# Code-book loop on pairs of banks with the inner bias as contracted rows; attention masks on GpSimd

**Profile.** How to read it: one execution, slowest core, us unless ns; L and a number is a source line. 1 busy time by engine, 2 the same in 40 slices (tenths; PEclk the granted TensorE clock), 3 DMA queues, 4 the chain that set the end, 5 groups by cost and what they waited for, 6 DMA issues and landing times. The chain is left out here.

```text
span 3378.4 us, 38788 instructions
## 1 busy us (share of the span) xinstructions
PE 2420.1 (72%) x12612; PEld 1466.9 (43%) x12652; DVE 2345.2 (69%) x5884; ACT 1603.0 (47%) x2966; POOL 832.0 (25%) x414
## 2 busy tenths in 40 slices
PE   5869985889898876699931112788889767774457
PEld 4646652334343334399721111322222456664435
DVE  5763343999999996111378996688888699998521
ACT  3221214666665742011117773687788455555211
POOL 2000001767676761467300000000000011111032
PEclk9969996899999987799955555899999888887578
DMA  1230001111111100611100000334435300000221
GB/s 54 36 115 1 1 30 53 51 50 50 51 50 51 50 0 1 182 35 40 64 0 0 0 1 12 116 133 136 150 131 189 96 1 1 1 1 1 104 99 56
DMA packets 81798, 185.30 MB, mean 55 GB/s; under 512 B 35197, under 2 KB 52827, under 8 KB 76251
## 3 DMA queue, kind: packets, MB, share of 16 engines
q1 hardware_dynamic: 75452, 170.56, 14.9%
q0 software_dynamic: 6144, 12.25, 1.2%
HBM read 165.91 MB, written 24.77 MB: 56 GB/s over the span
## 5 line engine op out<-in xcount | busy, mean ns | idle before, releaser
L2109 POOL TENSOR_TENSOR mam_st<-mam_du,mam_b_rows 128x1536 f32<-128x1536 f32 x128 | 439.5, 3441 | 172.9 <-PE mam_ysum L2178 172.3
L2339 DVE TENSOR_TENSOR_SCAN mam_st<-mam_da,mam_st 128x512 f32<-128x512 f32 x384 | 441.0, 1204 | 35.9 <-ACT mam_da L2279 18.2
L2178 PE MATMUL mam_ysum<-mam_st,held_ident 128*128 128x512 f32 x768 | 389.6, 647 | 2.2 <-DVE mam_st L2345 2.2
L1745 ACT ACTIVATE cod_hp<-cod_up,cod_b 128x512 f32<-128x512 f32 x512 | 317.0, 704 | 84.2 <-PE cod_up L1606 84.0
L2279 ACT ACTIVATE mam_da<-mam_delta,mamw_decay 128x508 f32<-128x508 f32 x384 | 254.2, 683 | 185.8 <-DVE mam_st L2339 151.2
L2460 POOL TENSOR_TENSOR att_probs<-att_se,att_neg 128x1536 f32<-128x1536 f32 x16 | 55.1, 3441 | 937.6 <-DVE att_neg L2665 937.6
L2345 DVE TENSOR_TENSOR mam_st<-mam_st,mam_c_ps 128x1536 f32<-128x1536 f32 x128 | 224.4, 1753 | 17.0 <-PE mam_c_ps L2173 13.6
L2178 PEld LDWEIGHTS mam_ysum<-mam_st,held_ident 128*128 128x128 f32 x768 | 158.7, 207 | 166.9 <-issue 159.7
L558 DVE SCALAR_TENSOR_TENSOR held_h<-x_dn,held_gate,held_h 128x192 f32<-128x192 f32 x256 | 89.1, 410 | 183.5 <-PE x_dn L525 181.8
L2665 DVE MATCH_REPLACE8 att_neg<-att_top,att_neg 128x128 f32<-128x128 f32 x768 | 201.1, 275 | 0.7 <-issue 0.6
L1887 DVE TENSOR_TENSOR cod_hp<-cod_hp,cod_gate 128x512 f32<-128x512 f32 x256 | 163.1, 676 | 46.8 <-ACT cod_hp L1745 46.3
(11 more groups left out here) (543 smaller groups left out, 5339.2 us busy)
## 6 DMA issues: line engine op xcount, KB each, us to landing
cod_wide_gates<-gate_scratch SPq DMA_DIRECT2D x128, 512.0 KB, 3.8
mam_b_rows<-b_scratch SPq DMA_DIRECT2D x32, 1024.0 KB, 8.1
slot_scratch<-in_slot_fresh SPq DMA_DIRECT2D x2, 3860.0 KB
sw_w<-in_L_w SPq DMA_DIRECT2D x1, 6144.0 KB, 18.6
gr_w<-in_L_w SPq DMA_DIRECT2D x1, 5376.0 KB, 43.5
gr_w<-in_L_w SPq DMA_DIRECT2D x1, 4608.0 KB
sw_w<-in_L_w SPq DMA_DIRECT2D x1, 4608.0 KB, 31.9
gr_rows<-slot_scratch SPq DMA_DIRECT2D x40, 96.5 KB, 1.9
```

Of the source, the lines that this page charges most:

```text
L1745: nc.scalar.activation(hp[step % HOLD][:, j, :], up[u % BANKS][:], ACT.Gelu_apprx_tanh, bias=b1[:, sub * HT + f:sub * HT + f + 1]).then_in ...
L2109: nc.gpsimd.tensor_tensor(st[it % N_ST][:], du[r % 2][:], along(b_rows[:, p % RING, n % PIECE, :], 1, [P, MC, MT]), ALU.mult)\
L2178: last = nc.tensor.matmul(ysum[:, c, :], m.ident[:], st[it % N_ST][:, c, :], start=False, stop=(it % DS == DS - 1))
L2339: nc.vector.tensor_tensor_scan(fs, fa, fs, 0.0, ALU.mult, ALU.add).then_inc(scanned, 1)
```

**Starting point.**

- time, median of 3: 3378.95 us (3373.64 to 3380.23)
- profiled execution: 3380.26 us, span 3378.4 us
- granted TensorE clock, mean: 0.839 of full speed
- code-book loop, first to last GELU: 2173.3 to 2631.7 us
- in it, VectorE / ScalarE busy, 2286 to 2400 us: 95.92 / 87.45 of 114 us
- attention searches, first to last MAX8: 2678.2 to 3109.3 us
- in it, VectorE / ScalarE busy, 2705 to 3113 us: 391.82 / 221.25 of 408 us
- ScalarE, PSUM to SBUF, 128x512 f32 (L1737): 595 ns
- ScalarE, PSUM to SBUF, 128x1536 f32 (L2578): 1432 ns
- VectorE TENSOR_TENSOR, 128x512 f32 (L1887): 676 to 682 ns

**Task.**

```python
# code-book stage: S=8 spaces, R=16, M=64 codes, K=4 chosen, H=32 inner, 2048 tokens
z = jnp.einsum('nd,sdr->nsr', xf, P)
scores = jnp.einsum('nsr,smr->nsm', z, C)
topv, topi = jax.lax.top_k(scores, K)
w = jax.nn.softmax(topv, axis=-1)
h = jax.nn.gelu(jnp.einsum('nsr,nskrh->nskh', z, W1g) + b1g)     # W1g, b1g: rows of W1, b1 chosen by topi
yl = jnp.einsum('nskh,nskhr->nskr', h, W2g) + b2g
comb = jnp.einsum('nskr,nsk->nsr', yl, w)
out = jax.nn.gelu(comb.reshape(n, S * R) @ G1 + g1b) @ G2 + g2b
```

**Patch.** In the code-book stage the bias is split into three bfloat16 parts, which go through a scratch tensor in DRAM into three more rows of the weights `w1r` (96 rows become 99), and the same three rows of `zr` are set to 1.0 by GpSimd at the start. The four PSUM banks of the up product become two tiles of two banks, with one GELU without bias per tile; the two near gates become one tile with one multiply. The order of the matmuls in a step becomes: up pair 0, both gates, up pair 1, then the contraction of the step before. In the attention stage the mask becomes two `tensor_scalar` and one `tensor_tensor` on GpSimd, VectorE keeps one reduction, now after the second round of the search and negating by itself, the reciprocal is one round later, and ScalarE does its exponentials after the copies of the sequence before and its scaling last.

```diff
+KB = KR + NPART
+N_GATED = 3
...
-        b1 = s.sb("b1", [P, SS * HT])
+        b1 = s.sb("b1", [SS * HT, P])
+        b1_part = [s.sb(f"b1_part{i}", [SS * HT, P], BF16) for i in range(NPART)]
...
-        w1r = s.sb("w1r", [KR, SS, SM * SH], BF16)
-        zr = [s.sb(f"zr{i}", [KR, SS, GT], BF16) for i in range(2)]
+        w1r = s.sb("w1r", [KB, SS, SM * SH], BF16)
+        zr = [s.sb(f"zr{i}", [KB, SS, GT], BF16) for i in range(2)]
...
-        up = [s.psum(f"up{i}", [P, 512]) for i in range(BANKS)]
-        gate = [s.psum(f"gate{i}", [P, 512]) for i in range(GBANKS)]
+        up = [s.psum(f"up{i}", [P, 2, 512]) for i in range(2)]
+        gate = s.psum("gate", [P, QP, 512])
...
+            sp.wait_ge(b1_split, NPART)
+            for p in range(NPART):
+                sp.dma_start(m.b1_scratch[p], b1_part[p][:]).then_inc(b1_out, 16)
+            sp.wait_ge(b1_out, 16 * NPART)
+            sp.dma_start(w1r[KR:KB].rearrange("o s c -> o (s c)"),
+                         m.b1_scratch.rearrange("n r p -> n (r p)")).then_inc(b1_rows, 16)
...
+            for i in range(2):
+                nc.gpsimd.memset(zr[i][KR:KB, :, :], 1.0).then_inc(ones_set, 1)
...
+            def pair(g, k, h):                      # TensorE
+                step = g * STEPS + k
+                if step:
+                    pe.wait_ge(h_ready, 2 * step + h - 1)
+                for i in range(2):
+                    j = 2 * h + i
+                    sub, f = QS * (k // HT) + j, code_of(k, j)
+                    last = nc.tensor.matmul(up[h][:, i, :], w1r[:, sub, f * P:(f + 1) * P], zr[g % 2][:, sub, :],
+                                            start=True, stop=True)
+                last.then_inc(up_ready, 1)
+
+            def gates(g, k):
+                step = g * STEPS + k
+                if step:
+                    pe.wait_ge(gated, N_GATED * (step - 1) + 1)
...
-                    for j in range(QS):
-                        unit(g, k, j)
+                    pair(g, k, 0)
+                    gates(g, k)
+                    pair(g, k, 1)
                     if g + k:
                         down(g * STEPS + k - 1)
...
-                nc.scalar.activation(hp[step % HOLD][:, j, :], up[u % BANKS][:], ACT.Gelu_apprx_tanh,
-                                     bias=b1[:, sub * HT + f:sub * HT + f + 1]).then_inc(h_ready, 1)
+                nc.scalar.activation(hp[step % HOLD][:, 2 * h:2 * h + 2, :], up[h][:], ACT.Gelu_apprx_tanh)\
+                    .then_inc(h_ready, 1)
...
+            def near_gates(g, k):                   # VectorE
+                step = g * STEPS + k
+                v.wait_ge(h_ready, 2 * step + 1)
+                v.wait_ge(gate_ready, step + 1)
+                at = hp[step % HOLD][:, 0:QP, :]
+                nc.vector.tensor_tensor(at, at, gate[:], ALU.mult).then_inc(gated, 1)
+
+            def far_gates(g, k):
+                step = g * STEPS + k
+                v.wait_ge(h_ready, 2 * step + 2)
+                v.wait_ge(gates_in[step % GRING], 16 * (step // GRING + 1))
+                for j in range(QD):
+                    at = hp[step % HOLD][:, QP + j, :]
+                    nc.vector.tensor_tensor(at, at, wide_gates[:, step % GRING, j, :], ALU.mult).then_inc(gated, 1)
...
+            v.wait_ge(b1_in, 16)
+            nc.vector.tensor_copy(b1_part[0][:], b1[:]).then_inc(b1_split, 1)
...
             def logits(b):                          # attention, GpSimd
...
+            def bar(b):
+                x, cut = probs[b % 2][:], neg[b % NRING][:]
+                pool.wait_ge(plain, b + 1)
+                c.step(nc.gpsimd.tensor_scalar(cut, cut, -BAR, -BIG, ALU.min, ALU.max))
+                c.step(nc.gpsimd.tensor_scalar(cut, cut, BAR, 1.1, ALU.add, ALU.mult))
+                nc.gpsimd.tensor_tensor(x, x, cut, ALU.add).then_inc(barred, 1)
...
             for b in range(NB + 1):                 # attention, ScalarE
-                if b < NB:
-                    exponents(b)
                 if b + 2 < NB:
                     keep_dots(b + 2)
                 if b:
                     keep_turned(b - 1)
                     keep_mixed(b - 1)
                 if b < NB:
-                    normalise(b)
+                    exponents(b)
                 if b:
                     keep_row(b - 1)
                 if b + 3 < NB:
                     keep_qkv(b + 3)
+                if b < NB:
+                    normalise(b)
...
-            def mask(b):                            # attention, VectorE
-                v.wait_ge(summed, b + 1)
-                x, low = probs[b % 2][:], down[b % 2][:]
-                c.step(nc.vector.scalar_tensor_tensor(x, neg[b % NRING][:], BAR, x, ALU.add, ALU.min))
-                c.step(nc.vector.tensor_reduce(low, x, AX.X, ALU.max))
-                nc.vector.tensor_scalar(low, low, -1.0, None, ALU.mult).then_inc(lifted, 1)
+            def highest(b):
+                v.wait_ge(barred, b + 1)
+                nc.vector.tensor_reduce(down[b % 2][:], probs[b % 2][:], AX.X, ALU.max, negate=True).then_inc(lifted, 1)
...
-                    if b and r == ROUNDS // 2:
+                    if b and r == ROUNDS - 1:
                         invert(b - 1)
...
-                        if b and r == 0:
-                            mask(b - 1)
+                        if b and r == 1:
+                            highest(b - 1)
```

More of the change, by code:

```diff
@@ L1369 @@
 NBLK = SM // EB
-BANKS = 4
-GBANKS = 2
 HOLD = 3
@@ L1460, in codes_stage @@
                    for i in range(NPART)]
-        up = [s.psum(f"up{i}", [P, 512]) for i in range(BANKS)]
-        gate = [s.psum(f"gate{i}", [P, 512]) for i in range(GBANKS)]
+        up = [s.psum(f"up{i}", [P, 2, 512]) for i in range(2)]
+        gate = s.psum("gate", [P, QP, 512])
         comb = s.psum("comb", [P, 512])
         misc = s.psum("misc", [P, 512])
-        first_bank = up + gate + [misc]
+        first_bank = [x[:, i, :] for x in (up[0], up[1], gate) for i in range(2)] + [misc[:]]
         names = ("w_in p_in w1_in w1_split first_ready first_kept zeroed misc_ready misc_kept z_high z_low z_rest_ready z_mid "
                  "shifted exped weighted w_high w_rest w_mid w_low up_ready gate_ready h_ready gated downed "
-                 "comb_kept b2_ready dve act_own").split()
+                 "comb_kept b2_ready dve act_own b1_in b1_split b1_out b1_rows ones_set pool_gated").split()
         (w_in, p_in, w1_in, w1_split, first_ready, first_kept, zeroed, misc_ready, misc_kept, z_high, z_low, z_rest_ready, z_mid,
          shifted, exped, weighted, w_high, w_rest, w_mid, w_low, up_ready, gate_ready, h_ready, gated, downed,
-         comb_kept, b2_ready, dve, act_own) = (s.sem(n) for n in names)
+         comb_kept, b2_ready, dve, act_own, b1_in, b1_split, b1_out, b1_rows, ones_set, pool_gated) = (s.sem(n) for n in names)
         gates_out = s.sem("gates_out")
         gates_in = [s.sem(f"gates_in{i}") for i in range(GRING)]
-        N_IN = 10
+        N_IN = 9
         block = s.block()
@@ L1491, in _ @@
             sp.dma_start(w1, a["S_w1"]).then_inc(w1_in, 16)
+            sp.dma_start(b1[:], a["S_b1"]).then_inc(b1_in, 16)
             for dst, src in ((sel_w[:].bitcast(I16), "sel_w"), (sel_z[:].bitcast(I16), "sel_z"),
-                             (sel_g[:].bitcast(I16), "sel_g"), (b2, "S_b2"), (b2d[:], "S_b2d"), (b1[:], "S_b1"), (w2[:], "S_w2"),
+                             (sel_g[:].bitcast(I16), "sel_g"), (b2, "S_b2"), (b2d[:], "S_b2d"), (w2[:], "S_w2"),
                              (g1[:], "S_g1"), (g1b[:], "S_g1b"), (g2[:], "S_g2")):
                 sp.dma_start(dst, a[src]).then_inc(w_in, 16)
+            sp.wait_ge(b1_split, NPART)
[4 more added lines that the diff above has]
+                         m.b1_scratch.rearrange("n r p -> n (r p)")).then_inc(b1_rows, 16)
             def send_gates(g):
@@ L1509, in bring_gates @@
                 if step >= GRING:
-                    sp.wait_ge(gated, QS * (step - GRING + 1))
+                    sp.wait_ge(gated, N_GATED * (step - GRING + 1))
                 sp.dma_start(wide_gates[:, step % GRING].rearrange("p j t -> p (j t)"),
@@ L1599, in second_last @@
                 last.then_inc(misc_ready, 1)
[L1601 to L1614, removed]
+            def pair(g, k, h):
[12 more added lines that the diff above has]
+                    pe.wait_ge(gated, N_GATED * (step - 1) + 1)
+                for j in range(QP):
+                    f = code_of(k, j)
+                    half, code = f // NBLK, f % NBLK
+                    last = nc.tensor.matmul(gate[:, j, :], sel_g[:, code, :],
+                                            wt[g % 2][:, 2 * (QP * (k // HT) + j) + half, :], start=True, stop=True)
+                last.then_inc(gate_ready, 1)
             def down(step):
@@ L1629, in down @@
                                          start=True, stop=False)
-                pe.wait_ge(gated, QS * (step + 1))
```

(57 more changed lines are left out.)

**Outcome.** About level: a run takes 0.42% less time than it did.

The changed kernel takes 3362.34 us (median of five, 3359.22 to 3368.64) against 3378.95 us in the same session: ratio 0.9958, 95% interval 0.9947 to 0.9969. It is 16.6 us faster, where the prediction had 7.

The account below looks back on a forecast made before the run. Attention was taken as bound by VectorE; unloaded code-book steps had ScalarE and VectorE full, then a loop closing every two steps. 3379 less 23 us saved plus 16 lost (11, 3 and 2) gave 3372 us, range 3347 to 3396.

Parts of the forecast that it names:

- 23 us saved and 16 lost: Whole kernel: attention was to save 23 us net, the code-book stage to lose 16 us net.
- Mask off VectorE: Attention: taking the 1.76 us mask and a small negation off VectorE saves about 1.9 us a sequence, 28 us over fifteen.
- GpSimd hides its 10.3 us: Attention: GpSimd's mask replacement, about 10.3 us with waits, ends before VectorE wants it 11.6 us later, so VectorE should not wait.
- The 1.47 us taken over from a copy: Attention, GpSimd: each of the replacement's two passes over one operand was put at the copy's 1.47 us.
- The attention's tail: End of attention: the last sequence has no search to hide behind, so its tail grows by some 5 us.
- The unloaded code-book steps: Code-book loop without next-group work: 5.2 us per two steps, 2.6 a step, 0.2 more on some 56 steps, 11 us.
- The loaded steps: Code-book: 72 steps at about 4.3 us, waiting partly in the loop, partly on the next-group bank; allowed 3 us in all.
- The wide GELU: Code-book, ScalarE: one wide GELU should take 1.1 us and free ScalarE, against narrow ones of 0.60 us.
- The start costs 2 us: Code-book start: splitting the bias ahead of the first weights costs about 2 us.
- The way to slower: Loaded steps pay 20 us; GpSimd one-operand passes take 3.44 us, VectorE waits 2.5 us a sequence, attention gains nothing: about 3405 us.

**Why the prediction was right, and which terms were off.**

The change made the kernel faster because VectorE, which sets the pace of the attention, no longer masks the logits. With the attention half of the diff alone the kernel took 3347.24 us, 31.5 us less than before; with the code-book half alone it took 3386.16 us, 7.5 us more. The whole change measured 16.6 us faster, 3362.34 us, where the prediction said 7 us faster, 3372 us, inside its range of 3347 to 3396. The two main mechanisms were as forecast, the mask taken off VectorE and the longer loop in the code-book stage; sizes in both halves were too pessimistic (23 us saved and 16 lost, where the halves alone measured 31.5 and 7.5), and two smaller terms, the attention's tail and the loaded code-book steps, failed.

**Mask off VectorE, 1.9 us a sequence.** Right, and a little low. The spacing of the sequences fell from 27.40 to 25.27 us, 2.13 us each and 32 us over fifteen; 2.03 of the 2.13 is the mask, the negation and their gaps, directly seen on VectorE.

**GpSimd hides its 10.3 us inside two rounds of search, 11.6 us.** Right: 10.1 us against 11.8 us. The 1.47 us taken over from a copy for each pass over one operand was what they took. With the maximum moved back to where it was, after the first round, VectorE waited 4.34 us in every sequence and the kernel took 3425.21 us, more than before the change. So the later place of the maximum is as necessary as the offload. The Trainium skill (GPSIMD Engine Reference, Key points) says that GpSimd shares its SBUF interfaces with VectorE and that VectorE instructions with two SBUF inputs contend. The trace agrees with both sides. The searches read one input and did not slow, with a median of 276 ns per MAX8 before and after, though GpSimd's busy time beside them rose from 59 to 154 us. The old mask read two inputs, and in the kernel before the one of sixteen that met a GpSimd addition took 2.13 us instead of 1.76:

```profile
3116.39 0.59 POOL L2464 TENSOR_TENSOR held_h<-held_h,att_out_row 128x192 f32<-128x192 f32 x1
3116.46 2.13 DVE L2639 SCALAR_TENSOR_TENSOR att_probs<-att_neg,att_probs 128x1536 f32<-128x1536 f32 x1 [3.53 <-POOL att_probs L2460]
```

**The attention's tail grows by 5 us.** This term failed. From the last logits to the end of the stage it was 30.4 us before and 30.0 us in three kernels with the new attention; the changed kernel's own trace had 32.9 us, at a granted clock of 0.53 over its last 14 us against 0.71 to 0.76 in the three. The longer GpSimd chain is there: the last exponentials start 11.9 us after the logits, 7.6 us before the change. But the new ScalarE order, which the prediction passed over, takes the copies of the sequence before out of the last sequence's way: with the old order put back the tail was 33.4 us, and the spacing stayed at 25.27 us. The rows of that kernel and then of the changed one show the last scaling, 21.6 and 16.9 us after the last logits:

```profile
3111.58 3.60 ACT L2629 ACTIVATE att_probs<-att_probs,att_part 128x128 f32<-128x128 f32 x12
```
```profile
3118.22 3.61 ACT L2629 ACTIVATE att_probs<-att_probs,att_part 128x128 f32<-128x128 f32 x12
```

**The unloaded code-book steps, those without work for the next group, rise from 2.4 to 2.6 us, 11 us in all.** Right. The loop runs from a contraction over the up pair, its GELU, the near and the far multiplies to the contraction two steps on. It was put at 5.2 us and took 5.16, in steps of 2.39 and 2.77 us, and the unloaded steps together took 10.2 us more. That it is this loop, and not the single tile for the near gates, was shown by issuing the first up pair ahead of the contraction: steps of 2.38 us, now paced by VectorE, and a kernel of 3328.43 us. That the width of the near pair is what had lengthened it was shown by cutting only that pair in two again: steps of 2.40 and 2.50 us, 3344.36 us.

**The loaded steps, those with that work, pay 3 us.** The sign failed: they gave back 0.9 us, by the distances of the near multiplies. The 3 us were an allowance and not worked out, and the 4.3 us a step that the prediction gave them was misread: they took 4.0 us on average before and after. The kernel with only the near pair cut in two again splits the term. Its loaded steps took 4.6 us less than before the change, so widening the near pair cost them 3.7 us, and the rest of the code-book half gave them 4.6 us. What of that rest gave it was not separated; the likely cause is the cheaper GELU. The wide GELU, put at 1.1 us, took 1.02 us, and without the bias it also lost an operand: a narrow GELU took 597 ns against 688 with the bias. The Trainium skill (ScalarE: Activation LUTs, What ACT_TABLE_LOAD costs) puts an activation at 186 ns plus 0.833 ns an element, and about 93 ns more for a pointer operand such as a bias. By that the wide one takes 1.04 us, an estimate, and the trace agrees to 0.02 us; the 91 ns between the two medians agree with its 93. What the prediction only allowed for is how much the loaded steps wait in the same loop: issuing the up pair ahead of the contraction shortened each group's 24 loaded steps by 6.9 to 7.4 us.

**The start costs 2 us.** From the stage's first load to its first GELU the six kernels with the split took 2.0 to 3.4 us more than the kernel before, but the kernel with the attention half alone, whose code-book stage is untouched, also took 1.0 us more, so the cost is known to about 1 us. Of it 1.1 us are the split. The rest is the wait for the bias or, where that came early, GpSimd's 7.0 us of filling the rows of ones, which the prediction left out: the first cast of the split never ended before the fills did.

**The way to slower.** It had the loaded steps pay 20 us and GpSimd's passes over one operand take 3.44 us. Neither came: the loaded steps gave back 0.9 us, and the passes took 1.47 us. Its 3405 us do not follow from its terms either: 3379 us with 11, 20 and 2 us more and nothing gained in the attention are 3412 us, and the loop's 0.2 us a step is 0.28 us in it.

Still open: the code-book stage is 10.8 to 14.4 us longer in the four traces that have this half unaltered, while this half alone cost 7.5 us (4.7 to 12.2 by its interval) in whole executions. Untouched stages move by several us from one profile to the next (what lies ahead of the code-book stage took 2104.4 to 2113.4 us), so the two are not in conflict, but the runs do not fix the loss more closely.

**What to carry to other kernels.**

Before making units larger to save an engine's fixed cost, follow the chain that comes back to the same instruction and divide its length by the steps it spans. Here ScalarE's work fell by 59 us, but two steps went from 4.80 us, with ScalarE and VectorE both full, to 5.16 us, paced by the loop; reordering one pair of matmuls out of that loop was worth more (34 us) than the whole change (16.6 us). Work moved to a slower engine is free only if its consumer is moved too: count from the event that releases it to the place where it is needed, as 10.1 against 11.8 us here.

**What was not expected of the hardware.**

- Taking the bias operand off a GELU shortened it by 91 ns (688 to 597 ns at 128x512), apart from any gain of width.
- A bf16 cast on VectorE that takes 0.23 us took up to 1.93 us while GpSimd filled an SBUF tile, and ended 0.1 us behind the fill in five kernels.
- GpSimd was busy 2.6 times as long beside the searches (154 against 59 us) without a change in MAX8's 276 ns.
- A pass over one operand on GpSimd took 1.47 us for 128x1536 with two operations in it, as much as a plain copy of 97x1536, and a two-operand one 3.44 us.
